# Graph layer and mixture of experts on one core: in a round with a unit, each part ahead of the group's sums

## What was changed

In a round that takes in a unit, VectorE and TensorE each call `part(m, u)` ahead of `walk(it, u)` instead of behind it. VectorE also waits once, ahead of the rounds, until its own low parts of all expert weights are written. ScalarE, GpSimd and SyncE are as they were, and so are the rounds without a unit and the units behind the last round.

```diff
             raw_low(RAW_BATCHES - 1)
             low_weights(SLOTS - 1)
+            v.wait_ge(w_lo, SLOTS)
             with nc.Fori(1, ITERS, engines=[v.engine], head_slot={v.engine: 0}) as it:
                 v.reg_mov(limit, tile_value() >> 1)
                 with v.If(v.snap(unit) < v.snap(limit)):
                     m = unit_value()
                     for u in range(SLOTS):
+                        part(m, u)
                         walk(it, u)
-                        part(m, u)
                     v.reg_add(unit, unit, 1)
...
                 with pe.If(pe.snap(unit) < pe.snap(limit)):
                     m = unit_value()
                     for u in range(SLOTS):
+                        part(m, u)
                         walk(it, u)
-                        part(m, u)
                     pe.reg_add(unit, unit, 1)
```

## The computation

```python
# x: 12500 nodes x 256; src, dst: 200000 edges, sorted by dst
agg = jax.ops.segment_sum(feat[src], dst, num_segments=12500)   # feat = _layernorm(x)
x = x + jax.nn.relu((agg + feat) @ weight1)
tokens = _layernorm(x)
probs = jax.nn.softmax(tokens @ router_w.T, axis=-1)            # 8 experts, the best 2 of them
rw, re = jax.lax.top_k(probs, 2)
rw = rw / rw.sum(-1, keepdims=True)
combine = jnp.zeros((N, E)).at[jnp.arange(N)[:, None], re].set(rw)
out = tokens
for e in range(8):
    h = jax.nn.gelu(tokens @ w1[e] + b1[e], approximate=False)
    out = out + combine[:, e:e + 1] * (h @ w2[e] + b2[e])
x = x + out
```

## Where the time went without the edit

| | before |
|---|---|
| time, median of 3 | 2087.54 us |
| the profiled execution | 2085.78 us |
| its span | 2083.9 us |
| TensorE busy, products | 1843.4 us (88%) |
| VectorE busy | 1518.3 us (73%) |
| ScalarE busy | 860.8 us (41%) |
| GpSimd busy | 1492.0 us (72%) |
| chain of waits that ended last | TensorE 45%, GpSimd 32%, issue 13% |
| mean granted clock of TensorE | 0.986 |

### Its profile

The page is one execution under the profiler, slowest core; times in us unless marked ns, Lnnn a source line. Parts: engine busy times, 40 slices in busy tenths (PEclk is TensorE's granted clock), DMA queues, the critical chain, the costliest instruction groups (busy, mean ns, idle before and its releaser), DMA issues.

```text
span 2083.9 us, 54856 instructions
## 1 busy us (share of the span) xinstructions
PE 1843.4 (88%) x13351; PEld 1559.0 (75%) x13352; DVE 1518.3 (73%) x4210; ACT 860.8 (41%) x1796; POOL 1492.0 (72%) x1573
## 2 busy tenths in 40 slices
PE   0036999999999999999999999999899999899898
PEld 0005788788788888888888888878778778778778
DVE  8887777777777777777777777767667667667666
ACT  6854333433333433434434344343333343344334
POOL 7366777777777777777777777777777777777750
PEclk9987999999999999999999999999999999999999
DMA  8854444555444544445444444444444444444430
GB/s 306 318 176 145 144 140 144 143 145 149 140 140 138 147 141 143 140 139 145 138 146 139 138 140 137 144 135 136 138 129 139 138 132 134 136 132 131 136 104 16
DMA packets 211356, 302.29 MB, mean 145 GB/s; under 512 B 89832, under 2 KB 157440, under 8 KB 211328
## 3 DMA queue, kind: packets, MB, share of 16 engines
q0 software_dynamic: 75072, 205.10, 33.6%
q1 hardware_dynamic: 116144, 66.48, 11.0%
q10 hardware_dynamic: 20112, 30.41, 4.2%
HBM read 262.78 MB, written 39.06 MB: 145 GB/s over the span
## 4 chain that ended last, share of the span: by engine, by line
PE 45%; POOL 32%; issue 13%; DVE 4%; DMA 3%; ACT 3%; POOLq 0%; DVEq 0%; SPq 0%; ACTq 0%
POOL arena L420 29%; PE ps_hy L911 15%; PE ps_hy L927 13%; PE sums L879 11%; POOL raw L420 3%; PE ps_t L953 2%; DMA arena<-in_x 2%; PE ps_t L963 1%; ACT normed L1118 1%; PE ps_t L976 1%; ACT ps_hy L1136 1%; DVE stats L525 1%; PE ps_t L941 1%; PE ps_t L944 1%; DVE arena L544 1%
## 5 line engine op out<-in xcount | busy, mean ns | idle before, releaser
L420 POOL DMA_INDIRECT arena<-feature_table,idx x1368 | 1294.0, 946 | 458.8 <-issue 403.5
L1136 ACT ACTIVATE ps_hy<-ps_hy,b_sb 128x256 f32<-128x256 f32 x800 | 324.0, 444 | 988.8 <-PE ps_hy L911 988.8
L879 PE MATMUL sums<-arena,onehot 128*128 128x512 f16 x1704 | 439.3, 388 | 102.2 <-issue 44.8
L613 DVE SCALAR_TENSOR_TENSOR onehot<-node_wide,tile_base,dst_f 128x512 f32 x490 | 358.3, 748 | 133.7 <-PE sums L879 74.0
L722 DVE TENSOR_TENSOR hid_lo<-ps_hy,hid_hi 128x512 fp32r<-128x512 f32 x400 | 275.9, 690 | 228.3 <-ACT hid_hi L1141 221.8
L911 PE MATMUL ps_hy<-tok_hi,w_hi 128*128 128x256 f32 x1600 | 384.2, 321 | 8.0 <-issue 5.9
L879 PEld LDWEIGHTS sums<-arena,onehot 128*128 x1704 | 156.2, 98 | 256.1 <-issue 139.7
L911 PEld LDWEIGHTS ps_hy<-tok_hi,w_hi 128*128 128x128 f32 x1600 | 266.1, 191 | 83.1 <-issue 46.4
L911 PE MATMUL ps_hy<-tok_lo,w_hi 128*128 128x256 f32 x1600 | 322.3, 283 | 0.0
L911 PE MATMUL ps_hy<-tok_hi,w_lo 128*128 128x256 f32 x1600 | 321.3, 282 | 0.0
L927 PE MATMUL ps_hy<-w_hi,hid_hi 128*128 128x256 f32 x1604 | 320.3, 281 | 0.8 <-DVE hid_lo L722 0.8
(11 more groups left out here) (129 smaller groups left out, 1681.1 us busy)
## 6 DMA issues: line engine op xcount, KB each, us to landing
arena<-feature_table,idx POOLq DMA_INDIRECT x1368
out<-acc_out ACTq DMA_DIRECT2D x51, 256.0 KB
arena<-in_x SPq DMA_DIRECT2D x14, 896.0 KB, 7.6
feature_table<-arena ACTq DMA_DIRECT2D x14, 896.0 KB, 7.5
edge_sums<-staged SPq DMA_DIRECT2D x98, 128.0 KB
self_rows<-feature_table SPq DMA_DIRECT2D x49, 256.0 KB
agg<-edge_sums SPq DMA_DIRECT2D x49, 256.0 KB
x<-in_x SPq DMA_DIRECT2D x49, 256.0 KB
```

The source lines that it names most:

```text
L420: pool.indirect_dma_start(into, None, table, bass.IndirectOffsetOnAxis(ap=idx[:, c:c + 1], axis=0)).then_inc(row_in[u], 16)
L613: v.scalar_tensor_tensor(onehot[:, bass.ds(at, CHUNKS * P)].rearrange("p (c n) -> p c n", n=P), node_wide[:, 0:P].unsqueeze(1).to_broadcas ...
L879: mm = pe.matmul(sums[:, bass.ds(b, 2 * D)], onehot[:, bass.ds(a + j * P, P)], row, start=(first and j == 0), stop=False, skip_group_check ...
L1136: g = act.activation(ps_h[e & 1][:, f * P2:(f + 1) * P2], ps_h[e & 1][:, f * P2:(f + 1) * P2], ACT.Gelu, bias=b1_sb[:, e * HALVES + f:e * ...
```

## Expected

It took GpSimd's gathers to bound the kernel after the first rounds. A start cost of 3.3 us less an end gain of 3.8 us gave -0.5 us, so 2087.54 became about 2087.0 us, range 2083.5 to 2090.5.

## Measured

Run time stayed within half a per cent, up by 0.24%.

| | before | after |
|---|---|---|
| time, median | 2087.06 us (10 runs) | 2092.00 us (10 runs, 2089.86 to 2094.48) |
| the profiled execution | 2085.78 us | 2093.84 us |
| its span | 2083.9 us | 2092.0 us |
| TensorE busy, products | 1843.4 us | 1835.8 us |
| VectorE busy | 1518.3 us | 1523.0 us |

The ratio is 1.0024, with a 95% interval of 1.0016 to 1.0032: 0.24% slower. The two profiled executions lie 8.1 us apart, more than the 4.94 us of the medians. Of that, 1.7 us is there when the first gather starts, ahead of anything that the change reorders. In the profiles of this study that start lies between 110.7 and 114.8 us, also among kernels whose work ahead of it is the same, so it is scatter. The remaining 6.4 us is what one execution of each kernel shows; the medians say 4.94 us, with an interval of 3.3 to 6.7.

A forecast was written before the change was run, and what follows sets the result against it.

The forecast's parts named there:

- GpSimd's gathers bound the kernel after the first rounds: After the first rounds: a gather takes 946 ns plus some 0.30 us, 32 make a round of about 40 us.
- a part shifted in the middle buys or costs nothing: Steady state: parts and sums still alternate, each sum coming one part later; work taken off TensorE there buys nothing.
- Round 1 holds the gathers 3.3 us longer: Round 1: sums that free GpSimd's slots come one part later, so gathers are held about 3.3 us longer.
- The forecast's own terms, 7.4 less 3.6 us: Round 1: a part with its sum takes 7.4 us, the sum about 3.6, leaving some 3.5 us for the part.
- Since they then run back to back to the end, they end that much later: After round 1: gathers run without further holds, so the last ends about 3.3 us later.
- The tail starts about 3.8 us earlier: End: part 7 is done while rows are under way; 2024.49 less 2020.52, less a 0.2 us gap.
- the forecast allowed 0.2 us: End: the gap between the last sum and the next unit's first product on TensorE, taken as 0.2 us.
- The strongest way to the other side: Parts 1 and 2 hold slots 5 us more, tail wins only 1 us: 2092.5 us; slower by over 0.2%: 0.10.
- the two terms of the prediction: Start and end: gathers held 3.3 us longer, tail starting 3.8 us earlier, in sum -0.5 us.
- The cost at the start: Round 1: gathers held about 3.3 us longer because the sums freeing their slots come one part later.
- the gain at the end: End: tail starts about 3.8 us earlier because part 7 is already done when the last sum ends.

## Review

### Why the prediction was wrong

The forecast was no change, 2087.0 us in a range of 2083.5 to 2090.5; measured were 2092.00 us, 0.24% slower. The main cause is that the changed order makes TensorE free the gather slots later while GpSimd is waiting for them, in rounds 1 and 4, which delays all later gathers by some 6 us in the profiled executions, and that the end pays nothing of it back. The number that shows it: with the old order put back in rounds 1 to 24 alone the kernel took 2086.02 us, 0.9995 of the kernel before (0.9986 to 1.0005), though the other 24 rounds kept the change. With the changed order in rounds 1 to 8 alone it took 2092.82 us, the full loss. All these kernels have VectorE's added wait for its weights, so that wait is not the loss.

Point by point:

- *GpSimd's gathers bound the kernel after the first rounds, and a part shifted in the middle buys or costs nothing.* Right for this change. A gather takes 946 ns in both, and with the old or the changed order in rounds 25 to 48 the last gather starts 1902.5 or 1902.6 us behind the first. The margin is small, though: with TensorE's register load moved in between the last part and the last sum of each round, TensorE set the time itself, and the kernel took 2157.87 us.
- *Round 1 holds the gathers 3.3 us longer, as each sum comes one part later.* Right in mechanism and near in size: 3.7 us, counted from each execution's own first gather. The size is partly luck. The forecast's own terms, 7.4 less 3.6 us, give 3.8 us for the part, not 3.5 or 3.3. And the first hold grew by 6.0 us (1.08 to 7.09), as part 0 ran mostly at the low clock behind 11 us of idle time and took 6.5 us; shorter holds behind it (2.47 us became 0.78, 1.20 us became 0.30) gave back 2.6 us.
- *Since they then run back to back to the end, they end that much later.* This failed first. The gathers are held again in round 4. The kernel before already held two of them there a little (0.64 and 0.78 us of idle time instead of 0.30), each starting 1.3 us behind the sum that frees its slot, a sign that GpSimd had no free slot in hand. The change made it 2.21 and 1.61 us, 2.4 us more in all. The traces of the two kernels divide this. The later of the two sums that free these slots starts 10.3 us behind the start of its round before and 14.7 us after, so one part later is 4.3 us here, only 0.6 us more than what round 1 had already cost. The other 1.8 us is that round 4 itself begins later, counted from the first gather, as TensorE's idle time at the start of rounds 2, 3 and 4 grew from 0.92, 1.02 and 0.85 us to 1.50, 1.80 and 1.81 us. That division is read from one execution of each; no run changed one of the two alone. The sum had no term for either.
- *The tail starts about 3.8 us earlier.* This failed too; the tail was 0.1 us shorter. Part 7 did move ahead of the last sums. But with short sums as a round's last work, TensorE ran dry at the end of the loop: the next part's first product came 2.28 us behind the last sum, where the forecast allowed 0.2 us, and behind this idle time the granted clock fell from 1.00 to 0.50, which made the part 1.5 us longer (5.28 instead of 3.75 us). Between the end of the last sum and the next unit's first product the kernel before has 3.97 us, the time that could be won; 2.28 and 1.5 us of it are lost again. With TensorE's last round written out behind the loop, without its register load and the loop's end, the idle time was 1.14 us, the clock stayed at 1.00, the tail was 2.6 us shorter (66.1 instead of 68.7 us), and the kernel took 2089.25 us instead of 2092.00.
- *The strongest way to the other side was 2092.5 us: slots held for 5 us more, and a tail that wins only 1 us.* The time was close, and in part by luck. Its terms do not give it: 5 less 1 us on 2087.54 is 2091.5 us, and 2094.8 us if the 5 us come on top of the 3.3. The end was lost by another mechanism: it named a wait for the last tile's sums to be stored and loaded again, and the trace shows no idle time ahead of the transposes that read them.

With both cures together (old order in rounds 1 to 24, last round written out) the kernel took 2084.72 us, 0.9988 of the kernel before (0.9978 to 0.9998). So the two terms of the prediction were both real. The cost at the start was undersized, 6.1 us instead of 3.3, and the gain at the end was forecast without what the engine does between two pieces of work.

One explanation of mine fell on the way: that the register load at the round's end was the idle time. Moved ahead of part 7 it took most of the idle time away from the round's end (0.36 us a round instead of 1.40) but left TensorE idle ahead of part 7, for 2.14 us in the last round, and the time was 2093.68 us. Moved between part 7 and sum 7, it left the round's end, again without a load, idle for 1.93 us in the mean, with the clock at 0.50 behind many of these, and the kernel took 2157.87 us. The load and the loop's end both count. The Trainium skill, page "Advanced Engine Details and Errata", section "Sequencer and Instruction Queues", says that the sequencer pushes engine instructions into a queue and starts control instructions itself. These runs agree as far as they go, as a round's end with the load in it left 0.8 us of idle time on average behind 24 large products and 1.4 us behind a sum's 4 or 8 products. That this is the whole reason was argued, not measured by itself.

### What to carry to other kernels

Where one engine fills a ring of buffers and another empties it, a reorder that moves the release of a buffer by one piece of work costs about that piece, once, if the filler has nothing in hand at some point. At each later such point it also costs what the emptying engine has lost since. Every idle time of the filler above the usual in the profile before is a candidate for such a point, also the small ones in later rounds (0.64 and 0.78 us instead of 0.30 here). The check is whether the filler's start follows the release at a fixed distance, 1.3 us here. Put long queued work, not short, ahead of a loop's end and of register loads. A gain at the very end counts only if the engine that is to use it finds its next instruction ready: look at what stands between the last wait and the next product.

### What the runs showed of the hardware that was not expected

- In the changed kernel TensorE had 25 idle times of 1.7 us or more after round 1, and behind ten of them the granted clock fell to 0.50 for about 3 us. The shortest of the ten was 1.77 us (ahead of 1030.55 us); 1.81 us ahead of 301.33 us and 2.95 us ahead of 1371.50 us left it at 1.00, so the length of the idle time alone does not tell. Behind the shorter ones, 1.04 us ahead of 915.70 us or 1.14 us with the last round written out, it did not fall. At the end of the last round the fall came with a delay: TensorE ran its next products at 1.00 for about 1 us and then at 0.50, though it was fully busy.
- A place for one register load in a loop, moved by one step, changed the kernel by 66 us (2092.00 to 2157.87), more than anything else tried. In the profiled executions, 57 us apart, TensorE has 44 us more idle time on "issue" and 26 stretches at the low clock instead of ten.
- The start of the first gather scattered from 110.7 to 114.8 us between executions. Two profiles of different kernels can differ by 4 us ahead of anything that was changed. In two of the eleven profiles the gathers also came 1252.7 or 1252.8 ns apart instead of 1250.0, some 3 us over the run, with no change to them.
